# Value products at the head of each slot of a software-pipelined attention

**Trace summary.** One profiled execution on the slowest core, in us unless ns is written; L12 is line 12 of the kernel. 1 busy time (PEld: TensorE's weight loads), 2 busy tenths in 40 slices (PEclk: granted clock), 3 DMA queues, 4 the chain that ended last, 5 costly groups with the idle time before them and its releaser, 6 DMA issues.

```text
span 1108.9 us, 16536 instructions
## 1 busy us (share of the span) xinstructions
PE 1024.3 (92%) x5504; PEld 666.5 (60%) x5504; DVE 853.8 (77%) x1332; ACT 766.4 (69%) x1229; POOL 806.3 (73%) x453
## 2 busy tenths in 40 slices
PE   4858999899999999999999999999799985899998
PEld 4846655455546655555555555555456543878887
DVE  5856898879788878988999989898588983653343
ACT  2466787768777877878788888888588765253242
POOL 3531497879799989979999999999589886440300
PEclk8889999999999999999999999999899996899999
DMA  9442101211121120212011111121511123320000
GB/s 272 179 173 72 42 27 48 64 44 39 52 60 53 35 78 29 74 38 77 16 54 34 58 39 58 40 63 39 195 51 55 32 65 137 124 85 10 20 12 28
DMA packets 83508, 74.03 MB, mean 67 GB/s; under 512 B 21184, under 2 KB 71872, under 8 KB 83168
## 3 DMA queue, kind: packets, MB, share of 16 engines
q1 hardware_dynamic: 81920, 71.01, 20.5%
q10 hardware_dynamic: 1120, 1.84, 0.5%
q0 software_dynamic: 384, 0.14, 0.1%
HBM read 40.97 MB, written 15.20 MB: 51 GB/s over the span
## 4 chain that ended last, share of the span: by engine, by line
PE 58%; POOL 14%; issue 6%; DVE 5%; DMA 4%; ACT 3%; SPq 2%; POOLq 0%; DVEq 0%; ACTq 0%
PE ps L1369 23%; PE ps L1406 15%; POOL acc L1598 10%; PE ps L389 6%; PE ps L332 3%; PE ps L407 3%; PE ps L1356 3%; PE ps L1396 2%; PE ps L1385 2%; POOL QL L583 2%; DMA Ls<-l_scratch 1%; DVE top L1469 1%; DVE ring L1453 1%; PE ps L1371 1%; DMA XW<-XS 1%
## 5 line engine op out<-in xcount | busy, mean ns | idle before, releaser
L1598 POOL TENSOR_TENSOR acc<-acc,ring 128x1024 f32<-128x1024 f32 x210 | 502.8, 2394 | 38.6 <-ACT ring L1541 18.6
L1541 ACT ACTIVATE ring<-ring 128x1024 f32<-128x1024 f32 x272 | 288.3, 1062 | 99.8 <-DVE ring L1453 98.1
L1453 DVE TENSOR_TENSOR ring<-ring,ps 128x1024 f32<-128x1024 f32 x272 | 326.1, 1210 | 3.7
L1536 ACT ACTIVATE ring<-ps 128x512 f32<-128x512 f32 x544 | 295.7, 595 | 32.2 <-DVE top L1469 18.2
L1469 DVE TENSOR_TENSOR top<-ps,top 128x512 f32<-128x512 f32 x420 | 278.8, 689 | 33.3 <-PE ps L1369 20.2
L1406 PE MATMUL ps<-ring,KN 128*64 128x512 f32 x1088 | 270.8, 616 | 9.1 <-ACT Osb L1547 8.7
L1369 PE MATMUL ps<-QH,k_hi 128*128 128x512 f32 x544 | 240.4, 442 | 10.4 <-ACT ring L1536 9.1
L1369 PE MATMUL ps<-QL,k_hi 128*128 128x512 f32 x544 | 214.2, 394 | 0.0
L1369 PE MATMUL ps<-QH,k_lo 128*128 128x512 f32 x544 | 213.1, 392 | 0.0
L1369 PEld LDWEIGHTS ps<-QH,k_hi 128*128 128x128 f32 x544 | 102.7, 189 | 135.5 <-issue 76.6
L1406 PEld LDWEIGHTS ps<-ring,KN 128*64 128x64 f32 x1088 | 65.9, 138 | 122.4 <-issue 102.2
(11 more groups left out here) (183 smaller groups left out, 1296.5 us busy)
## 6 DMA issues: line engine op xcount, KB each, us to landing
XW<-XS SPq DMA_DIRECT2D x128, 64.0 KB, 1.9
Qf<-RS SPq DMA_DIRECT2D x128, 64.0 KB, 2.0
RB<-r_scratch SPq DMA_DIRECT2D x64, 128.0 KB, 2.9
o_scratch<-Osb SPq DMA_DIRECT2D x32, 256.0 KB, 2.2
outputs_first<-o_scratch SPq DMA_DIRECT2D x16, 512.0 KB, 6.9
X<-in_L_attn_x_dram SPq DMA_DIRECT2D x8, 512.0 KB, 9.4
QS<-qt_scratch SPq DMA_DIRECT2D x15, 256.0 KB, 3.1
RT<-in_rope_q_dram SPq DMA_DIRECT2D x15, 256.0 KB, 3.2
```

The source lines that it names most:

```text
L1453: v.tensor_tensor(piece, piece, ps[:, MB:MB + 2, :], ALU.subtract).then_inc(shifted, 1)
L1536: e.activation(ring[:, PLACE[n], o, :], ps[:, bank_of("score", n, o), :], ACT.Copy).then_inc(copied, 1)
L1541: e.activation(piece, piece, ACT.Exp, scale=SCALE).then_inc(probs_ready, 1)
L1598: e.tensor_tensor(a, before, ring[:, PLACE[m], :, :], ALU.add).then_inc(probs_summed, 1)
```

**Old kernel.**

| what | before |
|---|---|
| median of 3 runs | 1109.84 us |
| the profiled execution | 1110.74 us, span 1108.9 us |
| TensorE (PE) busy | 1024.3 us, 92% |
| VectorE (DVE) busy | 853.8 us, 77% |
| ScalarE (ACT) busy | 766.4 us, 69% |
| GpSimd (POOL) busy | 806.3 us, 73% |
| 550 to 650 us: PE, DVE, ACT, POOL busy | 100.00, 93.26, 83.63, 95.94 us |

**Computes.**

```python
q = jnp.concatenate([q_nope, q_pe], axis=-1)
k = jnp.concatenate([k_nope, k_rope], axis=-1)
scores = jnp.einsum('bqhd,bkhd->bhqk', q, k) * scale
scores = jnp.where(causal[None, None], scores, -jnp.inf)
probs = jax.nn.softmax(scores.astype(jnp.float32), axis=-1).astype(q.dtype)
out = jnp.einsum('bhqk,bkhv->bqhv', probs, v).reshape(bs, seq_len, H * VDIM)
return out @ wo.T
```

**Modification.** In TensorE's program of each slot the loop over the value products (`weigh`) stands at the head and no longer behind the rope projections. What is computed, the slots, the banks, the semaphores and the programs of the other engines stay as they are.

```diff
                     for n in range(SLOTS):
+                        for m in used_in[n]:
+                            weigh(m)
                         if n < STEPS:
                             scores(n)
                         for k in turned_in(n):
...
                             spread(k)
                         for r in projected_in[n]:
                             project(r)
-                        for m in used_in[n]:
-                            weigh(m)
                         for k in summed_in(n):
                             sum_columns(k)
```

**Effect.** Slower: a run takes 7.8% more time than it did.

With the value products at the head of each slot the kernel takes 1196.32 us (median of 4 runs, 1195.03 to 1198.29) against 1110.34 us before in the same session: a ratio of 1.0778, 95% interval 1.0753 to 1.0803. The change makes it 86 us slower.

The account below looks back on a forecast made before the run. TensorE was taken as only just the fullest engine in attention, then held by a closed ring of latencies. 104 us for ordinary slots, less 30 filled, plus 32 at job ends, rounded to 100, gave 1210 us, range 1160 to 1275.

Parts of the forecast that it names:

- The ring of latencies: Attention slots: scores, maximum, subtraction, exponential, second half of the pair, next scores close a chain of 5.7 us per two slots, not 4.9.
- the 0.48 us: Attention before the change: second half of a pair already waits 0.48 us for its exponential, ending at 316.20, despite scores ahead.
- The ordinary slots: Attention: about 130 of 144 groups of value products fall in ordinary slots and lose 0.8 us each, 104 us.
- turns, spreads and projections that fill the gap: Attention on TensorE: this other work fills part of the new gaps, an estimated 30 us back.
- The job ends: At 32 job ends the spread stands behind value products waiting for the last exponential, about 1 us each.
- The other side: Exponentials mostly done early, value products fill TensorE's waits for a free score bank: about 1098 us; chance of faster 0.04.

**Why the prediction was right in its size, with one term too large.**

The main cause of the 86 us is that sets of scores now wait behind value products whose exponential is not ready. With the value products put back behind the slot's scores, and turns, spreads and projections still behind them, the kernel lost 24.6 us against the kernel before and no longer 86: about 61 us of the loss are the scores'. With the spread ahead of the value products too it lost 9.5 us, so the spread held behind them is another 15 us. The last 10 us are, by elimination, turns and rope projections behind the value products. The order of the three rests on this one ladder of runs; taken in another order the parts would share differently, as they lean on each other.

**The ring of latencies held.** The prediction closed the chain scores, maximum, shift, exponential, second half of the pair, next scores, and gave it 5.7 us for two slots in place of 4.9. The trace after has 5.73 us in one ordinary turn of this ring (341.29 to 347.02 us), and 5.73 against 4.86 as medians of the 53 stretches between two groups of value products that hold scores alone. That the missing lead is the cause, and not the head of the slot, was shown by leaving TensorE's order changed and making shift and exponential one slot earlier: the median went back to 4.85 us, the idle time that the exponential ends ahead of the value products from 246.2 to 15.5 us, and the kernel to 1142.7 us. One reading in the prediction was off without harm: the 0.48 us for which the second half of a pair was said to wait before the change are idle time of the weight loads. The eight matmuls of that pair ran in one piece of 1.94 us, so the lead of one set of scores was just enough.

**The ordinary slots were over-priced.** The prediction counted 130 groups of value products at 0.8 us, 104 us, and took 30 us off for turns, spreads and projections that fill the gap: 74 us. The 108 stretches between two groups that do not begin in a slot with a spread grew by about 55 us with equal work (as read 42; but a stretch holds the value products of its first group before and of its second after, and a key tile more or less is taken out at 0.97 us). Only the 41 of them that are two slots long and hold scores alone paid the full price (0.77 us each); the 30 with a projection paid 0.3 us each, the 25 with a turn 0.4. What fills or shortens the gap gives back 104 - 55 = 49 us by that count, where 30 were allowed.

**The job ends came out in size, by another chain.** The prediction gave them 32 us, about 1 us for each of the 32, for a spread that stands behind value products waiting for a job's last exponential. The 30 stretches that begin in a slot with a spread grew by about 30 us with equal work (as read 43; in 15 of them a single key tile gives way to a pair). But there the next job's first pair is what waits: the scores, the spread, two shifts, an exponential and the copy of the old output follow each other ahead of it, 7.41 us from scores to scores in one such place. The copy was not in the prediction at all: TensorE's idle time until it rose from 8.7 to 41.7 us. Hardly any of that is the copy's own 0.58 us; it is what stands ahead of the copy in ScalarE's order. In that place it is the first exponential; when shift and exponential were made one slot earlier, it was mostly the copies of a slot's scores, and the wait stayed at 35.3 us. That the size fits is in part luck.

**The sum.** 74 + 32 = 106 us were in the sum, rounded to 100; 55 + 30 = 85 us were found between the groups of value products. The forecast of 1210 us, with 1160 to 1275, holds the time, 14 us above it, because the term for the ordinary slots was some 20 us too large and the rounding took 6 off.

**The other side did not happen.** The prediction named the case in which exponentials are mostly done early and the value products fill TensorE's waits for a free bank. The idle time of the scores' matmuls until a score copy frees their bank did fall, from 9.1 us before to 1.1 us after, so that part is real, but it is worth some 8 us beside the new wait.

The Trainium skill (PSUM — Partial Sum Buffer, Engine vs sequencer instructions) states that matmuls start and complete in program order, while a weight load may overlap matmuls in flight. The trace agrees: scores whose inputs and bank are free do not pass value products that wait; the scores at 347.02 us start only after the second half of the pair at 346.01, although the score copy that frees their bank had ended by 341.20 us.

**What to carry to other kernels.**

On an engine that issues in program order, the place of a consumer in a slot is a part of its producers' latency budget. Before such a move, write down the chain that closes from the engine back to itself (here scores 1.1, maximum 1.3, shift 1.2, exponential 1.1 and second half of the pair 1.0 us) and compare it with the work that the engine has in between; where the work falls short, every turn pays the difference. If the order must change, give the lead back at the producer, one slot earlier, and look at the boundaries apart: there several such chains follow each other, and the costs of boundary and middle need not simply add. Here the new order in the 31 slots with a spread alone cost 24.5 us and in the 113 other slots with value products alone 37 us, but in all of them 86.

**What the runs showed of the hardware that was not expected.**

TensorE's granted clock fell for moments behind gaps. In three stretches of the trace after (from and to, length in us, then PE, PEld, DVE, ACT and POOL busy with their counts, the granted clock, the DMA's share and GB/s):

```profile
330.00:334.60 4.60, 2.01 (x8) 0.40 (x8) 4.24 (x7) 4.30 (x7) 4.46 (x4) 1.00 0.07 11
334.60:338.40 3.80, 3.80 (x12) 2.90 (x11) 2.03 (x4) 2.02 (x3) 3.66 (x3) 0.58 0.47 136
338.40:341.00 2.60, 2.60 (x12) 0.80 (x10) 2.60 (x4) 2.07 (x4) 2.60 (x2) 0.96 0.03 9
```

TensorE had been busy for 2.01 of 4.60 us, with no modelled gap longer than 1.77 us; then the granted clock was 0.58, most of the stretch at the lower of its two levels (1.2 GHz), and score products started 0.43 us apart in place of 0.23. The kernel before has such moments in the attention too:

```profile
215.00:219.50 4.50, 2.55 (x13) 1.56 (x11) 2.17 (x3) 2.03 (x3) 4.36 (x3) 1.00 0.14 43
219.50:226.40 6.90, 5.69 (x19) 2.87 (x18) 2.49 (x6) 3.87 (x8) 6.47 (x4) 0.54 0.06 19
```

There TensorE had been busy for 2.55 of 4.50 us, with a gap of 1.95 us, and the eight value products of a pair then took 3.68 us in place of 1.94. The clock is no cause of the loss as a whole: over the span it was 0.968 after and 0.967 before.
